# Token products of the batch after next, in thirds, in the late score slots of a fused audio-tower kernel

## The chip, the cores and the metric

One core of a Trainium2 chip runs the whole program. The metric is the device time of one execution in microseconds, the median over runs.

## The reference, cut to what matters

```python
def _L0_tok_ref(input, W, b):            # (8, 750, 256) -> (8, 744, 256)
    offsets = [0, 3, 6]
    x = jnp.concatenate([input[:, o:o + 744, :] for o in offsets], axis=-1)
    return jnp.einsum('btd,od->bto', x, W) + b

h = _L0_tok_ref(x, L0_tok_W, L0_tok_b)
h = h + _L0_attn_ref(_layernorm(h), Wk, Wq, Wv, Wp, bp)   # 16 causal heads of 16
h = h + _L0_ffn_ref(_layernorm(h), w1, b1, w2, b2, wr, br) # 4 experts, top 2, gelu
```

There are eight batches of 744 rows and 256 features. Each gets the token layer, a layer norm, causal attention with its projection, a second layer norm, a gate that picks two of four experts, and the experts. All rows are gathered by expert, so the experts run after all batches.

## The kernel before

A batch's 744 rows are six tiles of 124 (`NT`, `TT`), its 16 heads four groups of four (`NG`). Matrix products in float32 are made of three products of rounded parts (`split_product`).

**The token product** of one tile (`tok`) is 18 matmuls with 260 columns each, over parts `xp` of the input and `tokw` of the weights. VectorE adds the bias into `h1` and takes the statistics. The parts of the input are made from `xraw` by GpSimd (`x`: a copy and a subtraction for each of two halves). From `h1` come, in this order, the norm's factors on GpSimd (`norm`), six normalized tiles on ScalarE (`xn`), four turns (`turn`: three transposes on TensorE, a copy on ScalarE, a subtraction on VectorE), three additions of the output bias on GpSimd (`bias`), and eight key/query products (`qk`: six matmuls with 372 columns, a copy on ScalarE, a remainder on VectorE, two steps on GpSimd, a store by SyncE). SyncE then loads the stacks `kst` and `qst` of each group from memory (`load_stack`, `late_stack`).

**Attention** has two streams of work. `mx` products give each row's maximum, reduced by VectorE out of two banks (`mxb`); `st` products give the scores, which ScalarE exponentiates out of two banks (`stb`). After groups of scores GpSimd masks the edge and TensorE makes the products with the values (`pv`). The row sums and the outputs are then moved by DMA (`fold`), VectorE takes the reciprocal of the sums (`recip`), SyncE spreads it (`spread_out`, `spread_in`), GpSimd scales (`scale`) and TensorE projects (`proj`). A second norm (`norm2`, `scale2`), the gate (`gate`, `count`, `place`) and twelve scatters of rows (`scatter`) follow.

**What sets the order.** `body_events` writes the order by hand: a body of one batch has 104 score slots, one for each `st`; a slot has one score product and about one max product, and `put(s, ...)` places everything else beside slot `s`. Each engine goes through the same list in order and does its share, so what waits holds up all that follows on its engine. A body for batch `b` runs the attention of `b`, the late part (`recip`, `proj`, gate, scatters) of `b - 1`, and the early part of `a = b + 1`. `front_events` is the early part of batch 0 before the first body; its last entries are 39 max products. After the eighth body the experts run.

The side products (`tok`, `turn`, `qk`, `v`, `proj`, ...) share two PSUM banks, `pab`, which `bank_table` deals out in turn.

Lines of the profile that matter here: 1360 (matmuls of `split_product`), 1382 (turn), 1428 (`mx`), 1447 (`st`), 1472 (`pv`), 1408 (`proj`) on TensorE; 1030 and 1032 (token bias and statistics), 1044 (turn), 1052 (key/query remainder), 1065 and 1068 (max reductions), 1094 (reciprocal) on VectorE; 867 (exponential), 878 (`xn`) on ScalarE; 679 and 682 (`x`), 708 (scatter), 719 (mask) on GpSimd.

Of the kernel before, what the change touches and what calls it, by code (L numbers as in the profile page):

```python
# [66 lines left out]
PB = 3  # L67

# [20 lines left out]
def front_events():  # L89

    for i in range(NT):
        yield "tok", i
# [24 lines left out]
def body_events(first, last):  # L117
# [11 lines left out]
    for i in range(NT):  # L129
        put(5 + i, "v", i)  # L130
        if not last:
            put(11 + 2 * i, "tok", i)
        if not first:
            put(23 + 2 * i, "proj", i)
    if not first:
# [8 lines left out]
        put(36, "norm2", 0)  # L144
        for i, s in enumerate((39, 40, 42, 43, 45, 46)):
            put(s, "scale2", i)
        put(42, "h2_store", 0)
        for p, s in enumerate((48, 49, 51, 52)):
            put(s, "gate", p)
        put(54, "count", 0)  # L150
        put(55, "place", 0)
        put(56, "place", 1)
        for i, s in enumerate((58, 61, 64, 67, 71, 74, 78, 81, 84, 88, 91, 95)):
            put(57 + 2 * i if last else s, "scatter", i)
# [95 lines left out]
def over_batches(eng, emit):  # L250
# [3 lines left out]
    for b in range(NB):  # L254
        emit(bank_in_turn(body_events(b == 0, b == NB - 1)), b, b + 1)
# [77 lines left out]
def layer(nc, xT, tokWT, tokW, tokb, wkT, wqT, wvT, wpT, wp, bp, bcols, wr, br, wall, h1_s, qk_s, r_s, out, ws, xs, b1T, b2, base):  # L333
    with ExitStack() as es:
# [330 lines left out]
        def _(pool):  # L665
# [3 lines left out]
            def emit(events, b, a):  # L669
                for kind, n in events:  # L670
                    if kind == "x":
                        c, step = divmod(n, 2)
                        if n == 0:
                            pool.wait_ge(x_loaded, (a + 1) * (16 * KC))
                            if a:
# [916 lines left out]
```

## Time and profile before

| | us |
|---|---|
| median of 3 runs | 1689.45 |
| lowest, highest | 1686.09, 1692.04 |
| the profiled execution | 1681.01 |
| its span, first to last instruction | 1679.3 |
| front, to the first exponential | 95.88 |
| body 0 | 107.71 |
| body 5 (slots 0 to 103) | 115.01 |
| body 7, the last | 110.40 |
| experts | 666.25 |

Bodies begin with the exponential of their slot 0. In body 5 slot 11 is at 682.43 us, slot 23 at 703.39, slot 35 at 717.34, slot 59 at 747.69, slot 74 at 763.24, and body 6 begins at 787.25. In the last body slots 11 and 23 are at 912.94 and 927.26; in body 0 slots 11, 23 and 35 at 106.70, 126.89 and 138.92. In the rows, a number in square brackets is the idle time of the engine before the instruction, with what ended it. PEclk is the share of TensorE's full clock that was granted.

### The profile page before, as it was taken

The page shows a single profiled execution, that of the slowest core. Times are in us where ns is not written, and L with a number is a line of the kernel's source. Part 1 is how long each engine was busy: PE and PEld are TensorE (multiplying, and loading weights), DVE is VectorE, ACT ScalarE, POOL GpSimd, SP SyncE. Part 2 cuts the span into 40 slices and gives each one's busy share as a digit, 9 for nine tenths or more (in the row PEclk, how much of TensorE's full clock was granted, in tenths as well). Part 3 has the DMA queues.
Part 4 walks back from the last instruction along what each step waited for, and adds up shares of the span by engine and source line. Part 5 has one row for each costly group of instructions (what it writes and reads, how often), then busy time and mean ns, then how long its engine had stood idle before and what let it go on. Part 6 is the DMA issues. An engine that isn't in the chain of part 4 may idle for free.

```text
span 1679.3 us, 33288 instructions
## 1 busy us (share of the span) xinstructions
PE 1505.8 (90%) x10648; PEld 1177.2 (70%) x10648; DVE 1060.4 (63%) x3397; ACT 747.0 (44%) x1560; POOL 831.7 (50%) x928
## 2 busy tenths in 40 slices
PE   6698998997998988989988878899999999999997
PEld 5475575564664754755745426889999999999997
DVE  2466777686677687677776732755565555555553
ACT  1126645554565455456455541433333333333332
POOL 5315436646446457457364351355645444444444
PEclk9679999998998999999999878999999999999999
DMA  3613636636536456457266872555564554564560
GB/s 112 159 50 111 146 105 167 158 102 167 135 112 166 126 145 161 125 150 165 80 171 163 243 214 93 172 167 188 190 211 169 175 199 168 171 211 155 168 207 30
DMA packets 167548, 256.24 MB, mean 153 GB/s; under 512 B 31060, under 2 KB 98574, under 8 KB 167376
## 3 DMA queue, kind: packets, MB, share of 16 engines
q1 hardware_dynamic: 108816, 166.66, 34.4%
q10 hardware_dynamic: 34944, 50.34, 10.0%
q0 software_dynamic: 23616, 37.12, 7.8%
q8 instruction: 87, 1.43, 0.4%
q14 instruction: 85, 0.70, 0.1%
HBM read 173.92 MB, written 75.29 MB: 148 GB/s over the span
## 4 chain that ended last, share of the span: by engine, by line
PE 61%; issue 12%; DVE 12%; DMA 5%; ACT 4%; SPq 3%; POOL 3%; ACTq 0%; DVEq 0%; POOLq 0%
PE yb L1540 14%; PE l1b L1524 14%; PE pab L1360 9%; PE pvb L1472 7%; PE mxb L1428 6%; PE stb L1447 5%; DVE unused L1065 4%; DMA qst<-negp 2%; PE pab L1408 1%; SPq L599 1%; PE rb L1489 1%; ACT parts L941 1%; ACT hf L974 1%; POOL xs L708 1%; ACT prob L867 1%
## 5 line engine op out<-in xcount | busy, mean ns | idle before, releaser
L867 ACT ACTIVATE prob<-stb 124x496 f32<-124x496 f32 (+2 forms) x832 | 398.9, 505 | 368.9 <-PE stb L1447 351.0
L1065 DVE CUSTOM_DVE_ANT_0 unused<-mxb,mask_row 124x372 bf16<-124x372 f32 (+4 forms) x768 | 350.9, 484 | 79.4 <-PE mxb L1428 76.5
L1428 PE MATMUL mxb<-kst,qst 96*124 96x372 bf16 (+4 forms) x1024 | 312.2, 337 | 80.2 <-DVE mxp L1065 56.7
L1540 PE MATMUL yb<-w2p,hp 128*128 x2448 | 333.7, 281 | 12.1 <-DVE yo L1315 12.1
L1524 PE MATMUL l1b<-x2T,w1s 128*128 128x384 f32 x1632 | 338.8, 343 | 1.2 <-DVE x2T L1269 1.2
L1447 PE MATMUL stb<-qst,kst 99*124 99x372 bf16 (+4 forms) x1024 | 306.9, 333 | 32.8 <-ACT prob L867 18.5
L1540 PEld LDWEIGHTS yb<-w2p,hp 128*128 128x128 f32 x2448 | 319.3, 189 | 22.7 <-issue 22.6
L974 ACT ACTIVATE hf<-l1b,b1c 128x384 f32<-128x384 f32 x272 | 158.1, 581 | 344.6 <-PE l1b L1524 337.8
L1524 PEld LDWEIGHTS l1b<-x2T,w1s 128*128 128x128 f32 x1632 | 276.6, 190 | 1.5 <-DVE x2T L1269 1.4
L1428 PEld LDWEIGHTS mxb<-kst,qst 96*124 96x124 bf16 x1024 | 136.8, 142 | 168.0 <-DVE mxp L1065 105.2
L1301 DVE CAST hp<-hf 128x384 fp32r<-128x384 f32 x272 | 106.2, 391 | 230.5 <-ACT hf L974 225.1
L719 POOL TENSOR_SCALAR_AFFINE_SELECT prob<-prob 124x496 f32<-124x496 f32 x192 | 118.0, 623 | 268.9 <-ACT prob L867 267.8
L1447 PEld LDWEIGHTS stb<-qst,kst 99*124 99x124 bf16 x1024 | 133.4, 140 | 163.3 <-ACT prob L867 86.8
L708 POOL DMA_INDIRECT xs<-xrow,place x96 | 132.4, 1380 | 120.2 <-issue 120.2
L1472 PE MATMUL pvb<-prob,vaug 124*17 124x372 f32 (+2 forms) x2304 | 188.8, 444 | 2.9 <-POOL prob L719 2.9
L1303 DVE TENSOR_TENSOR hp<-hf,hp 128x384 fp32r<-128x384 f32 x272 | 164.0, 603 | 9.4
L780 POOL DMA_INDIRECT acc<-out,xg x102 | 105.8, 1037 | 110.2 <-DMA out<-acc,xg 89.1
L1068 DVE TENSOR_REDUCE mxp<-mxb 124x1 f32<-124x372 f32 (+1 forms) x256 | 129.9, 508 | 45.9 <-PE mxb L1428 42.7
L786 POOL TENSOR_TENSOR acc<-acc,yo 128x256 f32<-128x256 f32 x102 | 84.4, 847 | 146.6 <-DVE yo L1315 118.5
L789 POOL DMA_INDIRECT out<-acc,xg x102 | 104.4, 1024 | 26.3 <-issue 20.7
L1360 PE MATMUL pab<-tokw,xp 128*124 128x260 f32 x864 | 117.2, 291 | 0.0
L1360 PEld LDWEIGHTS pab<-tokw,xp 128*124 128x124 f32 x864 | 109.2, 187 | 1.1
(182 smaller groups left out, 1492.7 us busy)
## 6 DMA issues: line engine op xcount, KB each, us to landing
w1s<-ws SPq DMA_DIRECT2D x34, 2048.0 KB, 8.8
qk_s<-parts SPq DMA_DIRECT2D x64, 279.0 KB, 3.6
xg<-xs SPq DMA_DIRECT2D x34, 396.0 KB, 8.2
kst<-qk_s SPq DMA_DIRECT2D x32, 279.0 KB, 3.8
qst<-qk_s SPq DMA_DIRECT2D x32, 279.0 KB, 5.3
wraw<-in_w_all ACTq DMA_DIRECT2D x32, 256.0 KB, 4.1
ws<-whi ACTq DMA_DIRECT2D x32, 256.0 KB
ws<-wlo ACTq DMA_DIRECT2D x32, 256.0 KB
```

The costliest lines, as they stand in the source:

```text
L708: pool.indirect_dma_start(out=xs, out_offset=bass.IndirectOffsetOnAxis(ap=place[:, k, i:i + 1].bitcast(u32), axis=0), in_=xrow[:, i, :], i ...
L867: act.activation(dst, src, ACT.Exp, scale=DH ** -0.5).then_inc(exp_done, 1)
L974: act.activation(hf[:, n % HFB, :], l1b[n % L1B][:, 0:TILE], ACT.Gelu, bias=b1c[:, bass.ds(owners[t] * NM + m, 1)]).then_inc(gelu_done, 1)
L1065: done = dve.tensor_tensor_reduce(out=unused[:, n % 2, e * w:(e + 1) * w], in0=src, in1=mask_row[:, T - w:T], scale=1.0, scalar=-3.0e38, o ...
L1068: done = dve.tensor_reduce(top, src, AX.X, ALU.max)
L1303: dve.tensor_tensor(hp[1][:, n % HPB, :], hf[:, n % HFB, :], hp[0][:, n % HPB, :].bitcast(fp32), ALU.subtract).then_inc(h_split, 1)
L1360: done = nc.tensor.matmul(out, lhs[x][c], rhs[w][c], start=(n == 0), stop=(n == len(steps) - 1))
L1428: done = nc.tensor.matmul(out, qst[g % NG][0:ROWS, h + e, TT * i:TT * i + TT], kst[g % NG][0:ROWS, h + e, k0:k0 + w], start=True, stop=True)
L1447: done = nc.tensor.matmul(out, kst[g][:, h, TT * j:TT * j + TT], qst[g][:, h, q0:q0 + w], start=True, stop=True)
L1472: done = nc.tensor.matmul(pvb[2 * DH * h:2 * DH * h + DH + 1, s, q0 - s * HALF:q1 - s * HALF], vaug[:, j, HG * (g % NG) + h, :], p, start= ...
L1524: done = nc.tensor.matmul(l1b[n % L1B][:, 0:TILE], w1s[t % 2][:, w, c, 128 * m:128 * m + 128], x2T[x][:, t % 2, c, :], start=(k == 0), sto ...
L1540: done = nc.tensor.matmul(yb[i][:, 0:D], hp[x][:, n % HPB, 128 * i:128 * i + 128], w2p[w][:, bass.ds(owners[t], 1), m, :], start=(m == 0 a ...
```

## The change

A body makes the token products of batch `b + 2` where it made those of `b + 1`. They stand in slots 59 to 94 and no longer in 11 to 21, and each of the six is cut into three parts of six matmuls in three neighbouring slots; the three parts keep one bank. What hangs on them in a body moves forward: the norm from slot 22 to 1, its six tiles from 24 to 34 to 11 to 16, the turns to 14 to 18, the key/query products from 38 to 47 and 59 to 68 to 21 to 50. The conversions of the input (`x`) move from slots 2 to 8 to 36 to 48 and work for batch `b + 2`. Projections start at slot 27 and no longer at 23, and the second norm, the gate and the scatters stand one to three slots later. Bodies 6 and 7 have no token products (`ahead`). The front makes those of batch 1 too: four between its last four key/query products, two after the max products of group 0. Its input is converted by ScalarE and VectorE (`x_top_early`, `x_split_early`).

```diff
+TOK_PARTS = 3
+TOK_SLOT = (59, 66, 73, 83, 86, 92)
@@ front_events
+    yield "x_top_early", 1
+    yield "x_split_early", 1
     for n in range(8):
         yield "qk", n
-        if n in (5, 7):
-            yield "load_stack", n - 5
-            yield "load_stack", n - 4
-    yield from mx_events(0, NMX + LEAD)
+        if n in (3, 5):
+            yield "load_stack", n // 2 - 1
+        if n >= 4:
+            for part in range(TOK_PARTS):
+                yield "tok", (1, n - 4, part)
+    yield "x_load", 2
+    yield "load_stack", 2
+    yield "load_stack", 3
+    yield from mx_events(0, NMX)
+    for i in (4, 5):
+        for part in range(TOK_PARTS):
+            yield "tok", (1, i, part)
+    yield from mx_events(NMX, NMX + LEAD)
@@ body_events
-        if not last:
-            put(11 + 2 * i, "tok", i)
         if not first:
-            put(23 + 2 * i, "proj", i)
+            put(27 + 2 * i, "proj", i)
+        if ahead:
+            for part in range(TOK_PARTS):
+                put(TOK_SLOT[i] + part, "tok", (1, i, part))
...
-        for p in range(2 * KC):
-            put(2 + 2 * p, "x", p)
-        put(22, "norm", 0)
+        if ahead:
+            for p in range(2 * KC):
+                put(36 + 4 * p, "x", p)
+            put(53, "x_load", 2)
+        put(1, "norm", 0)
         for i in range(NT):
-            put(24 + 2 * i, "xn", i)
-        for n, s in enumerate((30, 32, 35, 36)):
+            put(11 + i, "xn", i)
+        for n, s in enumerate((14, 15, 17, 18)):
             put(s, "turn", n)
-        for p, s in enumerate((35, 36, 37)):
+        for p, s in enumerate((17, 18, 19)):
             put(s, "bias", p)
-        put(53, "h1_store", 0)
-        for n in range(4):
-            put(38 + 3 * n, "qk", n)
-            put(59 + 3 * n, "qk", n + 4)
-        put(51, "load_stack", 0)
-        put(72, "load_stack", 1)
-        put(35, "x_load", 1)
+        put(35, "h1_store", 0)
+        for n, s in enumerate((21, 25, 29, 33, 38, 42, 46, 50)):
+            put(s, "qk", n)
+        put(41, "load_stack", 0)
+        put(62, "load_stack", 1)
@@ split_product
                 steps = [(c, x, w) for c in range(len(lhs[0])) for x, w in ((0, 0), (0, 1), (1, 0))]
-                for n, (c, x, w) in enumerate(steps):
+                each = len(steps) // parts
+                for n in range(part * each, (part + 1) * each):
+                    c, x, w = steps[n]
```

TensorE in body 1, slots 11 to 13, before (`pab` with `tokw` is a token product, `mxb` a max product, `stb` a score product, `pvb` a product with the values):

```order
L1447 MATMUL stb<-qst,kst 124x310
L1428 MATMUL mxb<-kst,qst 124x372
L1360 MATMUL pab<-tokw,xp 124x260 x18
L1447 MATMUL stb<-qst,kst 124x310
L1428 MATMUL mxb<-kst,qst 124x248 x2
L1472 MATMUL pvb<-prob,vaug 17x372 x8
L1447 MATMUL stb<-qst,kst 124x310
L1428 MATMUL mxb<-kst,qst 124x248 x2
L1360 MATMUL pab<-tokw,xp 124x260 x18
```

And after, slots 11 to 14:

```order
L1489 MATMUL stb<-qst,kst 124x310
L1470 MATMUL mxb<-kst,qst 124x372
L1489 MATMUL stb<-qst,kst 124x310
L1470 MATMUL mxb<-kst,qst 124x248 x2
L1514 MATMUL pvb<-prob,vaug 17x372 x8
L1489 MATMUL stb<-qst,kst 124x310
L1470 MATMUL mxb<-kst,qst 124x248 x2
L1489 MATMUL stb<-qst,kst 124x310
L1470 MATMUL mxb<-kst,qst 124x124 x4
L1424 MATMUL pab<-ident,xn 128x124 x3
```

The two token products are gone from these slots, and the first turn stands in slot 14.

TensorE in body 1, slots 59 to 61, before (`pab` with `qkvw` last is a key/query product):

```order
L1447 MATMUL stb<-qst,kst 124x372
L1428 MATMUL mxb<-kst,qst 124x496
L1360 MATMUL pab<-xnT,qkvw 128x372 x6
L1447 MATMUL stb<-qst,kst 124x310
L1428 MATMUL mxb<-kst,qst 124x372
```

And after:

```order
L1489 MATMUL stb<-qst,kst 124x372
L1470 MATMUL mxb<-kst,qst 124x496
L1398 MATMUL pab<-tokw,xp 124x260 x6
L1489 MATMUL stb<-qst,kst 124x310
L1470 MATMUL mxb<-kst,qst 124x372
L1398 MATMUL pab<-tokw,xp 124x260 x6
```

Thirds of a token product stand in neighbouring slots where one key/query product stood.

VectorE in body 1 around the reciprocal (line 1094) of slot 10, before:

```order
L1094 RECIPROCAL invs<-sums 48x124
L1065 ISA unused,mxp<-mxb,mask_row 124x372
L1065 ISA mxp 124x1
L1030 TENSOR_TENSOR h<-pab,tokb_row 124x260
L1032 BN_STATS stats<-h 124x6
L1065 ISA unused,mxp<-mxb,mask_row 124x248
```

And after, where it is line 1130:

```order
L1130 RECIPROCAL invs<-sums 48x124
L1101 ISA unused,mxp<-mxb,mask_row 124x372
L1101 ISA mxp 124x1
L1101 ISA unused,mxp<-mxb,mask_row 124x248
```

The reciprocal keeps its place among the max reductions, and the token product's evacuation behind it is gone.

## Rows read from the trace of the kernel before

**Rows 1.** The page: busy times of the engines, and the last chain by engine.
```profile
PE 1505.8 (90%) x10648; PEld 1177.2 (70%) x10648; DVE 1060.4 (63%) x3397; ACT 747.0 (44%) x1560; POOL 831.7 (50%) x928
...
PE 61%; issue 12%; DVE 12%; DMA 5%; ACT 4%; SPq 3%; POOL 3%; ACTq 0%; DVEq 0%; POOLq 0%
```

**Rows 2.** Windows: length, then PE, PEld, DVE, ACT, POOL busy, PEclk, DMA.
```profile
0.00:95.88 95.88, 61.67 (x259) 45.75 (x260) 40.66 (x121) 12.95 (x23) 40.76 (x56) 0.75 0.50 129
95.88:203.59 107.71, 98.33 (x730) 64.89 (x729) 74.59 (x277) 59.76 (x132) 39.86 (x54) 0.96 0.36 99
...
672.24:787.25 115.01, 103.73 (x779) 67.49 (x778) 86.24 (x325) 63.24 (x139) 64.58 (x74) 0.97 0.55 143
...
902.65:1013.05 110.40, 91.49 (x576) 44.58 (x580) 56.83 (x231) 56.66 (x121) 44.45 (x55) 0.80 0.76 215
```

**Rows 3.** Windows of body 5, cut at slots 11, 23, 35, 59, 74.
```profile
672.24:682.43 10.19, 10.19 (x85) 7.99 (x85) 6.36 (x22) 7.08 (x18) 9.00 (x9) 1.00 0.75 175
682.43:703.39 20.96, 20.40 (x175) 17.52 (x175) 13.73 (x46) 5.84 (x14) 3.72 (x4) 1.00 0.29 82
703.39:717.34 13.95, 12.98 (x97) 8.52 (x96) 12.14 (x44) 9.92 (x22) 6.14 (x9) 1.00 0.46 113
717.34:747.69 30.35, 25.22 (x167) 14.35 (x167) 23.74 (x100) 17.01 (x39) 15.26 (x20) 0.89 0.60 165
747.69:763.24 15.55, 13.59 (x96) 8.89 (x95) 11.66 (x47) 8.39 (x21) 13.66 (x16) 1.00 0.62 172
763.24:787.25 24.01, 21.34 (x166) 10.22 (x166) 18.60 (x70) 15.00 (x32) 16.80 (x19) 1.00 0.64 152
```

**Rows 4.** Windows: slots 11 to 22 of bodies 7 and 0, 23 to 34 of 0.
```profile
912.94:927.26 14.32, 11.09 (x66) 5.50 (x64) 10.02 (x35) 6.12 (x13) 4.50 (x5) 0.76 0.43 126
106.70:126.89 20.19, 20.18 (x174) 17.30 (x173) 12.05 (x45) 5.85 (x13) 2.01 (x3) 1.00 0.12 42
126.89:138.92 12.03, 9.27 (x72) 4.49 (x72) 8.32 (x32) 9.42 (x22) 5.72 (x8) 1.00 0.12 44
```

**Rows 5.** Timeline (start, us, engine, line): VectorE in body 5; VectorE, TensorE in body 7.
```profile
685.73 0.92 DVE L1094 RECIPROCAL invs<-sums 48x124 f32<-48x124 f32 x1 [3.77 <-issue]
...
916.23 0.92 DVE L1094 RECIPROCAL invs<-sums 48x124 f32<-48x124 f32 x1 [3.74 <-issue]
...
917.61 0.67 PE L1428 MATMUL mxb<-kst,qst 96*124 96x248 bf16 x2 [2.70 <-DVE mxp L1065]
```

**Rows 6.** Timeline of TensorE in body 5: first and last score product of three runs.
```profile
676.74 0.32 PE L1447 MATMUL stb<-qst,kst 99*124 99x372 bf16 x1
...
681.95 0.29 PE L1447 MATMUL stb<-qst,kst 99*124 99x310 bf16 x1
...
773.43 0.34 PE L1447 MATMUL stb<-qst,kst 99*124 99x310 bf16 x1 [0.22 <-ACT prob L867]
...
775.25 0.30 PE L1447 MATMUL stb<-qst,kst 99*124 99x310 bf16 x1
...
777.72 0.30 PE L1447 MATMUL stb<-qst,kst 99*124 99x310 bf16 x1
...
781.36 0.38 PE L1447 MATMUL stb<-qst,kst 99*124 99x372 bf16 x2
```

**Rows 7.** Groups by line, VectorE in body 5: busy us, mean ns, idle before.
```profile
L1052 DVE TENSOR_TENSOR rest<-pab,parts 128x372 f32<-128x372 f32 x8 | 4.4, 545 | 6.6 <-ACT parts L941 6.6
...
L1044 DVE TENSOR_TENSOR xnT<-pab,xnT 128x372 fp32r<-128x372 f32 x4 | 2.2, 540 | 0.4 <-ACT xnT L935 0.4
```

**Rows 8.** Groups by line, whole span: 48 token products, 64 key/query products.
```profile
L1360 PE MATMUL pab<-tokw,xp 128*124 128x260 f32 x864 | 117.2, 291 | 0.0
...
L1360 PE MATMUL pab<-xnT,qkvw 128*128 128x372 f32 x384 | 85.6, 363 | 3.4 <-DVE rest L1052 2.7 <-DVE xnT L1044 0.6
```

**Rows 9.** Timeline of TensorE in the front: the first max products.
```profile
69.83 0.88 PE L1428 MATMUL mxb<-kst,qst 96*124 96x372 bf16 x2 [9.23 <-DMA qst<-qk_s]
```

**Rows 10.** Timeline of TensorE in body 5, beside the gate.
```profile
738.65 0.34 PE L1428 MATMUL mxb<-kst,qst 96*124 96x310 bf16 x1 [1.66 <-DVE mxp L1065]
```

More of the change, by code:

```diff
@@ L91, in front_events @@
     for i in range(NT):
-        yield "tok", i
+        for part in range(TOK_PARTS):
+            yield "tok", (0, i, part)
     yield "x_load", 1
@@ L114, in pv_events, with body_events @@
     yield NST * (g + 1) + PV_LAG + 1, ("pv_copy", g)
-def body_events(first, last):
+def body_events(first, ahead, last):
     beside = {}
@@ L130, in body_events @@
         put(5 + i, "v", i)
-        if not last:
-            put(11 + 2 * i, "tok", i)
         if not first:
-            put(23 + 2 * i, "proj", i)
+            put(27 + 2 * i, "proj", i)
+        if ahead:
+            for part in range(TOK_PARTS):
+                put(TOK_SLOT[i] + part, "tok", (1, i, part))
     if not first:
@@ L143, in body_events @@
         put(19, "late_stack", NG - 1)
-        put(36, "norm2", 0)
-        for i, s in enumerate((39, 40, 42, 43, 45, 46)):
+        put(39, "norm2", 0)
+        for i, s in enumerate((41, 42, 44, 45, 47, 48)):
             put(s, "scale2", i)
-        put(42, "h2_store", 0)
-        for p, s in enumerate((48, 49, 51, 52)):
+        put(44, "h2_store", 0)
+        for p, s in enumerate((50, 51, 53, 54)):
             put(s, "gate", p)
[L150 to L154, printed above, removed]
+        put(56, "count", 0)
+        put(57, "place", 0)
+        put(58, "place", 1)
+        for i, s in enumerate((60, 63, 66, 69, 72, 75, 79, 82, 85, 89, 92, 96)):
+            put(59 + 2 * i if last else s, "scatter", i)
     for g, s in ((0, 45), (1, 60), (2, 86)):
@@ L234, in bank_table @@
     table, used = {}, [0]
+    open_bank = [None]
     def emit(events, b, a):
         for kind, n in events:
-            if kind in HOLDERS:
+            if kind == "tok" and n[2]:
+                table[kind, b, a, n] = open_bank[0]
+                if n[2] == TOK_PARTS - 1:
+                    open_bank[0] = None
+            elif kind in HOLDERS:
                 table[kind, b, a, n] = used[0] % PAB
+                assert open_bank[0] != used[0] % PAB
+                if kind == "tok":
+                    open_bank[0] = used[0] % PAB
                 used[0] += 1
@@ L672, in emit @@
                         c, step = divmod(n, 2)
+                        t = a + 1 if a else 0
                         if n == 0:
[L674 to L677 removed]
+                            pool.wait_ge(x_loaded, (t + 1) * (16 * KC))
+                            if t:
+                                pool.wait_ge(tok_full, t * NT)
                         if step == 0:
@@ L872, in emit @@
                             act.dma_start(xraw[:, c, :], xT[a + n, 128 * c:128 * c + 128, :]).then_inc(x_loaded, 16)
+                    if kind == "x_top_early":
+                        act.wait_ge(x_loaded, (n + 1) * (16 * KC))
+                        act.wait_ge(tok_full, n * NT)
+                        for c in range(KC):
+                            act.activation(xp[0][:, c, :], xraw[:, c, :], ACT.Copy).then_inc(x_top, 1)
                     if kind == "xn":
```

49 lines of the change are left out of this document (29 added, 20 removed).

## The prediction

> **What bounds the kernel now.** I read the page first [rows 1]: TensorE is busy for 90% of the span and the chain that ended last lies on PE for 61% of it, with VectorE next. That is an average over unlike stages, so the windows over the stages come second [rows 2]: the front (95.88 us, PE busy 61.67), a first body (107.71), six bodies with a full load (body 5: 115.01, PE 103.73, DVE 86.24), the last body (110.40) and then 666 us of experts, which the change doesn't touch. Third come the windows inside body 5, cut at the slots where the change moves work [rows 3]. The reader is to see three kinds of stretch. Slots 11 to 22 (682.43 to 703.39) are PE-bound: 20.40 of 20.96 busy, DVE only 13.73. Slots 23 to 34 are nearly so. From slot 35 to the end PE idles 5.1 + 2.0 + 2.7 us, while DVE has 54.0 us of work in 69.9 us: a slot that has only its score and its max product goes at DVE's pace. PE idles 11.3 us in the body. The change issues the same number of matmuls, so whatever it gains is idle time of PE, and whatever it loses is new idle time.
>
> **What stands under the token products now.** VectorE reaches the reciprocal of the previous batch at slot 10 and waits there for a DMA, 3.77 us in body 5 [rows 5], with the max reductions queued behind it. In body 5 PE works through that wait, since token product 0 (18 matmuls) is issued at slot 11. The last body has no token products and shows what is under them: DVE waits 3.74 us, and PE stands still for 2.70 us until a max bank is free [rows 5]. Slots 11 to 22 take 14.32 us there against 20.96 us in body 5 [rows 3, 4]. So taking out token products that keep PE busy for 2.44 us each (117.2 / 48), 14.6 us in all [rows 8], gives back 6.64 us.
>
> **The change, term by term, in a body like body 5.**
> Slots 0 to 10: PE has no idle time in 10.19 us [rows 3]. The four x conversions leave GpSimd and the norm comes in; PE sees neither. 0.
> Slots 11 to 22: six token products go; six norm activations, four turns and one key/query product come. The reciprocal starts 13.5 us into body 5 and 13.6 us into the last body [rows 5], whatever PE did, so it can't move. From its start to slot 23 the last body needs 927.26 - 916.23 = 11.0 us, of which most is DVE work. To that come four turn evacuations of 0.54 us and one remainder of 0.545 us on DVE [rows 7], 2.7 us; the activations of the first three norm tiles lie under the wait. Slot 23 then begins at 13.5 + 11.0 + 2.7 = 27.2 us in place of 31.15: -4.0 us. The bounds are -6.6 (the new work hides fully, as in the last body) and -2.5 (TensorE at its lower clock as well).
> Slots 23 to 34: two projections and two turns go elsewhere, three key/query products of about 1.3 us (85.6 / 64) come [rows 8]. PE has 12.98 of 13.95 us now; by my count it gets about 0.6 more. +0.6 (0 to +1.5).
> Slots 35 to 58: projections come in for turns, four key/query products stand there as before. The last one is now beside the gate work, under which PE stood for 1.66 us [rows 10]. PE has 5.1 us idle there [rows 3]. -0.3 (-2 to +1.5).
> Slots 59 to 103: four key/query products go. Their 1.34 us of busy time each overlap the neighbours a little at both ends; I take 1.25, so -5.0 us. Eighteen thirds of six matmuls over 260 columns come. The nearest row for such a slot is one with a value product, also six matmuls, over 256 columns: from 676.74 to 681.95 there are five slots, 1.04 us each [rows 6]. Slots with nothing beside them take (775.25 - 773.43) / 4 = 0.46 us in one run and (781.36 - 777.72) / 6 = 0.61 us in another [rows 6]; I take 0.53. A third adds 0.51 us, eighteen 9.2 us. The sum is +4.2; I take 0.3 off for waits of PE that lie there now: +3.9. The lower bound is that all 4.6 us of idle time are filled, 14.6 - 5.0 - 4.6 = +5.0, less what PE shows as busy in a DVE-bound slot only because its two matmuls stand apart, so +3; the upper bound is that nothing hides, 14.6 - 5.0 = +9.6.
> One body: 0 - 4.0 + 0.6 - 0.3 + 3.9 = +0.2; five of them (bodies 1 to 5) +1.0 us.
>
> **Body 0** has no reciprocal to wait for. Its slots 11 to 22 take 20.19 us, PE-bound [rows 4]. Without the token products they are like its slots 23 to 34, which hold the six norm tiles, two turns and no projection and take 12.03 us [rows 4]; with two more turns, a key/query product and the negation of the maxima I take 14: -6.2. The later stretches lose the norm tiles there and the turns after them and get three products: -2.5. The thirds cost +3.9. Together -4.8 us (-8 to 0).
> **Body 6** loses its token products and gets none. Slots 11 to 58 give -3.7 as above, slots 59 to 103 lose the key/query products, -4.8. GpSimd has 30 us of work in the last two stretches [rows 3] and the masks queue behind its scatters, so I give 1.5 back: -7.0 us (-10 to -3).
> **Body 7** only shifts its projections and gates by two to four slots: 0 (-2 to +2).
> **The front** gets six token products for batch 1, 14.6 us of PE time. Four of them stand between key/query products, where PE waits 9.23 us for the stack of group 0 [rows 9] and a few us more for banks: hidden, with what is late next the same stack, which is loaded a little earlier. The two copies on ScalarE and two subtractions on VectorE stand where both wait for the first key/query product. The other two products, 4.8 us, come between the maxima of groups 0 and 1, a DVE-bound run; two full max banks cover 1.1 us of them. With 2 us from the earlier stack: +1.5 us (0 to +6).
>
> **Sum.** +1.0 - 4.8 - 7.0 + 0 + 1.5 = -9.3 us, against the profiled execution, whose own time is 1681.0 us (span 1679.3). The median of the runs shown is 1689.45, 8.4 us above it. I put the change on the median: 1680 us, 0.55% faster. A measurement of this kernel can tell about 0.3%, 5 us.
>
> **Weighed against the skill.** The granted clock of the last body's slots 11 to 22 is 0.76, a stretch of the 1.2 GHz level in 2.4 GHz, right after the 2.70 us stop; in body 5 the same slots have 1.00 [rows 3, 4]. The Trainium skill, TensorE: Matmul & The Clock Gate, section "Why this matters for your kernels", says to leave no idle gaps between bursts of matmuls since the clock falls back. By that rule, the trace agrees, the change brings the lower clock to slots 11 to 22 of bodies 1 to 6, which is rival B.
>
> **Rivals.**
> A, slower: a third costs its full PE time. If a slot with a third isn't 1.04 us but PE's time on top of the plain slot, because each third starts behind a max bank that isn't free or holds its bank over three slots, slots 59 to 103 cost +9.6 and not +3.9 in six bodies: +34 us, to 1714. Half of it still gives 1697. It decides against the change from about +5.5 us in that stretch. For it speaks that PE is already 21.34 of 24.01 us busy from slot 74 on; against it the value-product slots. Chance 0.17 for over half of it.
> B, no change or a little slower: slots 11 to 22 run DVE-bound and at the lower clock, and the scores and turns there cost PE double. 14.32 x (1 - 0.76) x 2 = 6.9 us at half speed cost 3.4 us of PE time at most, of which about 2 shows, in six bodies: +12, to 1692. For it speaks the 0.76; against it that the last body's 14.32 us already contain it. Chance 0.15.
> C, faster: GpSimd has 13.66 of 15.55 us of work in slots 59 to 73 [rows 3]; the key/query parts leave it there, masks come earlier, and thirds fill waits that I left in. -1.5 us more in each of six bodies: 1670. Chance 0.22.
> D, the products move and PE's sum of idle time stays: what slots 11 to 22 give back, later slots take, and the front costs its upper bound. 1688. Chance 0.10.
> The forecast, within 5 us of 1680, has 0.36.
>
> **How the numbers follow.** Faster by over 0.3% (below 1684.4) are most of the forecast, all of C, and a bit of D and B: 0.56. Within 0.3% are B's larger part, D and the forecast's upper edge: 0.25. Slower (over 1694.5) is A with a bit of B: 0.19. The range runs from C with both bodies 0 and 6 at their better bound (1663) to half of A with a little of B (1701).
>
> **What would show it.** In the changed profile, bodies 1 to 5 should be within 3 us of their old length, body 6 shorter by some 7 and body 0 by some 5 us. DVE should still wait some 3.7 us for the reciprocal, and PE stand for about 2.7 us at slot 13 of every body from 1 to 6. Slot 23 should begin 27 us into a body, and slots 59 to 103 take 43 to 44 us where they took 39.56. The first max product should start no later than 70 us. If slots with a third take more than 1.1 us, A is at work; if the clock is low for more than one stretch in a body, B. The prediction is wrong if the reciprocal's wait has gone, or the front grew by over 6 us.

## The result, and the profile after

The changed kernel takes 1718.19 us (median of 4 runs, 1710.34 to 1727.71), the kernel before 1689.18 (4 runs): ratio 1.019, 95% interval 1.016 to 1.022. It is slower, clear of noise, where the forecast was 0.55% faster, and it lies outside the range, 17 us above its upper end.

The page after, busy times of the engines and the last chain by engine:

```profile
span 1708.6 us, 33288 instructions
...
PE 1515.1 (89%) x10648; PEld 1192.4 (70%) x10648; DVE 1092.3 (64%) x3399; ACT 753.3 (44%) x1562; POOL 831.4 (49%) x924
...
PE 62%; DVE 12%; issue 12%; ACT 4%; POOL 4%; DMA 3%; SPq 2%; ACTq 1%; DVEq 0%; POOLq 0%
```

Against [rows 1] VectorE has 32 us more of work with two instructions more: the same operations have become longer. The page doesn't tell where the 29.3 us of span went. Windows do, with the columns of [rows 2]: the front, body 0 and body 5, then body 5 cut at slots 11, 23, 35, 59, with slots 35 to 46 and 47 to 58 also apart, and at 74:

```profile
0.00:103.42 103.42, 74.22 (x367) 59.93 (x368) 47.95 (x143) 14.62 (x25) 39.03 (x55) 0.82 0.49 127
103.42:209.23 105.81, 96.15 (x729) 64.66 (x727) 75.61 (x276) 60.70 (x132) 41.12 (x55) 0.96 0.37 100
696.61:816.00 119.39, 103.49 (x779) 68.77 (x779) 91.66 (x325) 64.05 (x140) 64.72 (x74) 0.96 0.51 132
696.61:706.90 10.29, 10.29 (x85) 8.08 (x86) 6.48 (x22) 7.11 (x19) 6.36 (x7) 1.00 0.82 188
706.90:723.72 16.82, 12.00 (x84) 7.63 (x83) 12.39 (x39) 10.81 (x24) 6.75 (x6) 0.90 0.32 94
723.72:738.28 14.56, 14.21 (x104) 10.35 (x104) 10.89 (x34) 7.39 (x16) 8.41 (x12) 1.00 0.74 175
738.28:772.03 33.75, 25.87 (x169) 14.11 (x168) 26.44 (x94) 16.33 (x37) 18.21 (x23) 0.90 0.52 138
738.28:755.00 16.72, 13.73 (x92) 8.38 (x91) 12.41 (x53) 8.57 (x21) 10.11 (x13) 1.00 0.67 163
755.00:772.03 17.03, 12.14 (x79) 5.72 (x78) 14.04 (x41) 7.76 (x18) 8.11 (x10) 0.80 0.37 113
772.03:787.61 15.58, 14.21 (x114) 10.01 (x113) 13.44 (x55) 7.15 (x17) 8.75 (x8) 1.00 0.65 173
787.61:816.00 28.39, 26.91 (x232) 18.60 (x230) 22.02 (x85) 15.26 (x32) 16.23 (x18) 1.00 0.32 84
```

Against [rows 3] the reader is to see a body whose parts came out near the forecast but for slots 35 to 58. The same cuts of before for slots 35 to 46 and 47 to 58 are:

```profile
717.34:731.78 14.44, 12.65 (x90) 8.20 (x91) 11.73 (x53) 9.99 (x24) 8.95 (x12) 1.00 0.47 141
731.78:747.69 15.91, 12.57 (x79) 6.15 (x77) 12.01 (x47) 7.02 (x16) 6.31 (x9) 0.79 0.71 186
```

| body 5, us | before | change forecast | change measured |
|---|---|---|---|
| slots 0 to 10 | 10.19 | 0 | +0.10 |
| 11 to 22 | 20.96 | -4.0 | -4.14 |
| 23 to 34 | 13.95 | +0.6 | +0.61 |
| 35 to 46 | 14.44 | | +2.28 |
| 47 to 58 | 15.91 | | +1.12 |
| 35 to 58 together | 30.35 | -0.3 | +3.40 |
| 59 to 103 | 39.56 | +3.9 | +4.41 |
| sum | 115.01 | +0.2 | +4.38 |

Slots 35 to 58 miss by 3.7 us, the rest of the body by 0.5. The 29.3 us are 7.5 in the front, -1.9 in body 0, +23.1 in bodies 1 to 5 (7.2, 3.1, 4.6, 3.9 and 4.4; +1.0 was forecast for the five), -1.5 in body 6 and 2.0 from body 7 on. Over all eight bodies slots 35 to 58 are 23.8 us longer.

### The profile page after: what moved, and what is told of

It is laid out like the page before. It is cut to its first block, busy times and chain, and to the rows that moved or that the text cites. A ratio compares the mean times of both kernels' runs of the same rounds, so it can differ in the third digit from the quotient of the medians.

```text
span 1708.6 us, 33288 instructions
## 1 busy us (share of the span) xinstructions
PE 1515.1 (89%) x10648; PEld 1192.4 (70%) x10648; DVE 1092.3 (64%) x3399; ACT 753.3 (44%) x1562; POOL 831.4 (49%) x924
## 4 chain that ended last, share of the span: by engine, by line
PE 62%; DVE 12%; issue 12%; ACT 4%; POOL 4%; DMA 3%; SPq 2%; ACTq 1%; DVEq 0%; POOLq 0%
PE yb L1582 14%; PE l1b L1566 14%; PE pab L1398 8%; PE pvb L1514 8%; PE mxb L1470 7%; PE stb L1489 6%; DVE unused L1101 2%; PE pab L1450 2%; DVE mxp L1104 2%; PE rb L1531 1%; POOL xs L733 1%; ACT hf L1004 1%; DMA qst<-negp 1%; ACT prob L892 1%; DVE yo L1351 1%
## 5 line engine op out<-in xcount | busy, mean ns | idle before, releaser
L1470 PE MATMUL mxb<-kst,qst 96*124 96x372 bf16 (+4 forms) x1024 | 314.2, 341 | 101.4 <-DVE mxp L1101 55.7
L1489 PEld LDWEIGHTS stb<-qst,kst 99*124 99x124 bf16 x1024 | 137.7, 143 | 136.6 <-ACT prob L892 75.3
L1398 PE MATMUL pab<-tokw,xp 128*124 128x260 f32 x864 | 144.5, 311 | 2.2 <-DVE rest L1088 2.2
L1398 PEld LDWEIGHTS pab<-tokw,xp 128*124 128x124 f32 x864 | 123.0, 197 | 4.6 <-issue 2.4
```

Of the source, the lines that this page charges most:

```text
L1398: done = nc.tensor.matmul(out, lhs[x][c], rhs[w][c], start=(n == 0), stop=(n == len(steps) - 1))
L1470: done = nc.tensor.matmul(out, qst[g % NG][0:ROWS, h + e, TT * i:TT * i + TT], kst[g % NG][0:ROWS, h + e, k0:k0 + w], start=True, stop=True)
L1489: done = nc.tensor.matmul(out, kst[g][:, h, TT * j:TT * j + TT], qst[g][:, h, q0:q0 + w], start=True, stop=True)
```

## The first experiments: the reciprocal, the input parts, the pieces

What stands in the slots that miss? Two candidates: the gate's VectorE operations beside a GpSimd subtraction of the input parts, and the second norm of slot 39, for which ScalarE waits. Beside them a side question, the wait of the reciprocal. The timeline of the changed kernel shows the wait and the stop as forecast, VectorE first and then TensorE, in body 5:

```profile
710.17 0.92 DVE L1130 RECIPROCAL invs<-sums 48x124 f32<-48x124 f32 x1 [3.73 <-issue]
...
711.55 0.42 PE L1470 MATMUL mxb<-kst,qst 96*124 96x248 bf16 x2 [2.68 <-DVE mxp L1101]
```

**Input parts back at their old slots.**

```diff
-                put(36 + 4 * p, "x", p)
+                put(2 + 2 * p, "x", p)
```

> The changed kernel with the four input conversions of GpSimd back at slots 2, 4, 6 and 8 of a body (they still work for batch b + 2). Theory P: in slots 47 to 58 VectorE's small gate operations stand beside a GpSimd subtraction (the one of x at slot 48 takes 1.79 us, and the first gate operation 1.41 us where it took 0.21 before) and start their work when it ends, so the gate takes longer, the max reductions behind it come later and TensorE idles. With x gone from slots 36 to 48 the first gate operation falls to some 0.2 us, slots 47 to 58 get 0.7 to 1.5 us shorter in bodies 1 to 5, and the total falls by 4 to 8 us. Rival Q, the late part's own distances (norm2, its factors, scale2) are what slots 35 to 58 lose, and x is innocent: the gate operation stays long or its length doesn't matter, and the total moves by less than 2 us. Both expect slots 35 to 46 to stay long.

Measured: 1714.77 us, ratio 1.017 (1.0135 to 1.0205). The operation did get shorter. VectorE's gate rows, of the changed kernel first and then of this one (busy, mean ns of one); the other two rows read there as in the changed kernel:

```profile
L1151 DVE TENSOR_TENSOR logit<-mv,wr_sum 124x24 f32<-124x24 f32 x8 | 8.5, 1064 | 0.0
L1170 DVE TENSOR_TENSOR above<-above,level 124x96 f32<-124x96 f32 x8 | 8.4, 1051 | 0.3
L1164 DVE TENSOR_TENSOR above<-logit 124x96 f32<-124x96 f32 x8 | 6.2, 773 | 0.0
```

```profile
L1151 DVE TENSOR_TENSOR logit<-mv,wr_sum 124x24 f32<-124x24 f32 x8 | 4.6, 575 | 0.0
```

In the kernel before, line 1115 is the same operation as 1151, 1134 as 1170, 1128 as 1164:

```profile
L1134 DVE TENSOR_TENSOR above<-above,level 124x96 f32<-124x96 f32 x8 | 3.8, 474 | 0.3
L1128 DVE TENSOR_TENSOR above<-logit 124x96 f32<-124x96 f32 x8 | 2.5, 318 | 0.0
L1115 DVE TENSOR_TENSOR logit<-mv,wr_sum 124x24 f32<-124x24 f32 x8 | 1.7, 206 | 0.0
```

A tiny operation takes five times as long beside GpSimd's 1.80 us subtraction, and about half of what it gained goes when the subtraction goes. The Trainium skill, GPSIMD Engine Reference, section "Specifications", says that GpSimd shares its SBUF interfaces with VectorE and contends with VectorE instructions that have two SBUF inputs; the row of line 1151 agrees, 206, 1064 and 575 ns. But slots 47 to 58 of body 5 only fell from 17.03 to 16.96 us, and those of bodies 1 to 5 by 1.7 us together where theory P wanted 0.7 to 1.5 in each, so this isn't where most of the time is. The 3.4 us between the medians are within the noise.

**The reciprocal later**, so that VectorE has reductions to do while the DMA is under way.

```diff
-        put(10, "recip", -1)
-        put(11, "spread_out", -1)
-        put(14, "spread_in", -1)
+        put(14, "recip", -1)
+        put(15, "spread_out", -1)
+        put(17, "spread_in", -1)
```

> The changed kernel with the reciprocal of the previous batch at slot 14 in place of 10, its store at 15 and its load at 17. Theory: VectorE's wait of 3.7 us at slot 10, which the token products covered before, is now bare, and TensorE stands for 2.7 us in slot 13 of bodies 1 to 7. With four more slots of max reductions ahead of the wait, TensorE's stop of 2.7 us shrinks to under 1 us and slots 11 to 22 get 1.5 to 2.7 us shorter in each of bodies 1 to 7: total -10 to -18 us. Rival: slots 11 to 22 are bound by VectorE's work and the normalized tiles anyway, and only the place of the idle time moves: less than 4 us in all. Slots 23 to 58 should not move unless the scaled output then comes too late for the projections (slot 27), which would show as a wait for the load of the inverse sums.

Measured: 1693.52 us, ratio 1.0047 (1.002 to 1.0074), 24.7 us under the changed kernel and more than the 10 to 18 expected. Slots 11 to 22 of body 5, and the reciprocal, which no longer waits:

```profile
696.16:709.28 13.12, 10.56 (x84) 6.46 (x82) 11.07 (x39) 10.43 (x24) 6.92 (x7) 1.00 0.40 121
```

```profile
699.89 0.92 DVE L1130 RECIPROCAL invs<-sums 48x124 f32<-48x124 f32 x1
```

3.7 us less than the changed kernel's 16.82, and the granted clock is 1.00 for 0.90. TensorE's longest stop there is 1.02 us now, for 2.68. Bodies 1, 5 and 6 look like this. In bodies 2, 3 and 4 the same slots still take 16.23, 15.63 and 14.61 us at granted clocks of 0.79, 0.78 and 0.88, body 4 with the same stop of 1.02 us: the lower clock doesn't follow from that stop alone, and no run isolates why it stays there. The saving is real, but of a price that the forecast had counted; it isn't the unforeseen loss.

**The second norm's pieces two slots later.**

```diff
-        for i, s in enumerate((41, 42, 44, 45, 47, 48)):
+        for i, s in enumerate((43, 44, 46, 47, 49, 50)):
```

> The changed kernel with the six activations of the second norm at slots 43, 44, 46, 47, 49, 50 in place of 41 to 48. Theory Q: since the norm's factors are asked for at slot 39 and used at slot 41, two slots later and not three as before, ScalarE stands at slot 41 for the power on GpSimd (1.34 us), with the exponentials behind it; that is the 2.2 us that slots 35 to 46 gained in bodies 1 to 7. With two more slots in between, slots 35 to 46 get 1.5 to 2 us shorter in each of bodies 1 to 7, some of which slots 47 to 58 take back: total -6 to -12 us. Rival: VectorE is the engine that is late there (it waited 1.7 us for the first key/query remainder of slot 38), and the time stays within 2 us.

Measured: 1711.78 us, ratio 1.0148 (1.0117 to 1.018). The time fell by 6.4 us, the low end of what was expected. Slots 35 to 46 fell by 0.71 us in bodies 4 to 6, under half of the 1.5 to 2 expected, and slots 47 to 58 took back 0.3 of it in bodies 4 and 5; over eight bodies slots 35 to 46 fell by 3.5 us. The wait is part of the loss, not all.

**The kernel before with only its late part moved**: projections from 27, second norm at 39, pieces from 41, gate from 50, counts, places and scatters, as the change has them; no token product moves.

> The kernel before, with one part of the change: projections from slot 27 on, second norm at 39, its activations at 41 to 48, gate at 50 to 54, count 56, place 57 and 58, scatters one or two slots later; token products, turns and key/query products stay. Theory Q: the closer distances of the second norm cost by themselves, some 1 to 2 us in slots 35 to 46 of bodies 1 to 7, total +5 to +12 us over the kernel before. Rival P: they only cost together with the products that the change moves beside them, and this kernel takes the time of the kernel before within 4 us.

Measured: 1722.51 us, ratio 1.0202 (1.0161 to 1.0243): 35 us slower than its own base (1687.11), three times and more of the 5 to 12 expected. Slots 35 to 58 of its eight bodies are 22.1 us longer than before, where the changed kernel's are 23.8. The move of the token products is not needed for the loss there. The shift that came with it, which the forecast gave -0.3 us a body, is enough. Here it also makes slots 59 to 103 longer, by 18 us in all, which no run explains.

## Which part of the shift, and what the rest is worth

**The whole late part back, in the changed kernel.**

```diff
-            put(27 + 2 * i, "proj", i)
+            put(23 + 2 * i, "proj", i)
...
-        put(39, "norm2", 0)
-        for i, s in enumerate((41, 42, 44, 45, 47, 48)):
+        put(36, "norm2", 0)
+        for i, s in enumerate((39, 40, 42, 43, 45, 46)):
...
-        for p, s in enumerate((50, 51, 53, 54)):
+        for p, s in enumerate((48, 49, 51, 52)):
```

> The changed kernel with the late part at its old slots: projections from 23, the second norm at 36, its pieces from 39, the gate from 48, count and places from 54, scatters from 58. Theory S (the shift of the late part is the unforeseen loss): slots 35 to 46 give back their 16.2 us over eight bodies, 47 to 58 some 3 more, 23 to 34 gain up to 3 for the projections; sum -15 to -25 us against the changed kernel, 1693 to 1703 us. Rival T (the loss in slots 35 to 58 comes from the key/query products and the x parts that stand beside the gate, whatever the late part's slot): the late part only changes places with them, -5 to +5 us, 1713 to 1723.

Measured: 1697.55 us, ratio 1.0066 (1.0045 to 1.0086), 20.6 us less. Slots 35 to 46 of body 5 stand 0.1 us below the kernel before, 23 to 34 at +2.9 (+1.8 in bodies 1 to 4). Theory S holds for slots 35 to 46 and for the sum. Slots 47 to 58 keep 1.1 to 1.5 us over the kernel before in bodies 1 to 5, so there T isn't refuted.

**The same with the late reciprocal.**

> The same, and the reciprocal at slot 14 with its moves at 15 and 17. If both causes are separate, their savings add: 24.7 us (measured for the reciprocal alone) and 15 to 25, so 1668 to 1680 us, faster than the kernel before (1687). Rival: with the projections at slot 23 again the later reciprocal makes them wait, since the scaling behind it ends later too; then slots 23 to 34 lose 1 to 2 us in each of seven bodies and the time is 1680 to 1690.

Measured: 1677.63 us, ratio 0.9954 (0.9939 to 0.9968). The two savings nearly add, 40.6 us together for 20.6 and 24.7 apart, and this version is faster than the kernel before.

**The front's last two token products as thirds** between the max products.

```diff
-    yield from mx_events(0, NMX)
-    for i in (4, 5):
-        for part in range(TOK_PARTS):
-            yield "tok", (1, i, part)
-    yield from mx_events(NMX, NMX + LEAD)
+    for n in range(2 * TOK_PARTS):
+        yield from mx_events(6 + 3 * n, 9 + 3 * n) if n else mx_events(0, 9)
+        yield "tok", (1, 4 + n // TOK_PARTS, n % TOK_PARTS)
+    yield from mx_events(24, NMX + LEAD)
```

> The changed kernel with the front's last two token products spread as thirds between the max products of groups 0 and 1, three max products apart. Theory: as in a body a third costs 0.5 us there, 3 us in all where the two whole products cost 6.4 us; front -3.4 us, bodies unchanged, 1714 to 1716 us. Rival: each third costs its whole 0.8 us and the wait of the first bank, front within 1 us of the changed kernel's.

Measured: 1716.2 us, ratio 1.0182 (1.0156 to 1.0207). In the profile the front is 2.8 us shorter, 100.6 us. But in the other versions with the changed kernel's front it takes 103.0 to 105.2, and in those with the thirds below 101.4, 104.4, 103.3 and 101.5, so a saving of up to 3 us is likely and not shown; in the medians 2 us can't be told from nothing.

**Whole token products** in place of thirds (`TOK_PARTS = 1`).

> The changed kernel with each token product whole, in the first of its three slots. Theory (thirds hide partly): a third adds 0.5 us to a slot, three of them 1.5; a whole product is 2.44 us of PE against two full max banks that cover 0.5 to 1.1 us, so it costs 1.3 to 1.9 us: between -1 and +2.5 us for slots 59 to 103 of a body, -6 to +15 us in all, 1712 to 1733. Rival A of the prediction (a third holds its bank over three slots and costs its full time or more): whole products are cheaper, -5 us or more in slots 59 to 103 of each body, 1690 or less.

Measured: 1744.44 us, ratio 1.0344 (1.0313 to 1.0376), 26 us over the changed kernel and beyond both expectations. Slots 59 to 73 and 74 to 103 of body 5:

```profile
798.03:816.10 18.07, 17.16 (x127) 12.44 (x127) 13.17 (x56) 7.05 (x16) 8.69 (x8) 0.94 0.60 154
816.10:848.27 32.17, 28.40 (x219) 17.05 (x217) 21.70 (x84) 15.01 (x31) 16.18 (x17) 0.95 0.32 81
```

50.24 us against 39.56 before; with the forecast's own -5.0 for the key/query products a whole product costs (10.68 + 5.0) / 6 = 2.6 us, and thirds (4.41 + 5.0) / 18 = 0.52 each. No run shows the -5.0. Slots 74 to 103 need no such term, since no key/query product left them: three whole products make them 32.17 - 24.01 = 8.16 us longer, 2.7 each and more than the 2.44 us that one keeps TensorE busy, and eleven thirds 28.39 - 24.01 = 4.38 us, 0.40 each. Rival A is refuted, and the thirds save over 1 us a product. Full max banks hid nothing of a whole one.

**Projections alone back** (`put(23 + 2 * i, "proj", i)`).

> The changed kernel with only the projections back at slots 23 to 33; the second norm stays at 39 and its pieces from 41, the gate at 50. Theory N (slots 35 to 46 are long since the second norm stands at 39, right behind the value product and key/query product of slot 38, with its pieces two slots behind it): the +2.3 us of slots 35 to 46 stay in bodies 1 to 7 within 0.8 us; slots 23 to 34 grow by 1.2 us as with the whole late part back, 1714 to 1724 us. Rival Q (they are long since the last projections stand in them, at 35 and 37): +2.3 falls to 0 or below, and the time is 1700 to 1706.

Measured: 1717.56 us, ratio 1.0178 (1.014 to 1.0216). Slots 35 to 46 keep +1.4 to +3.3 in bodies 1 to 7. It isn't the projections.

**Gate, counts, places and scatters alone back** (from 48, 54, 55 and 58).

> The changed kernel with only gate, count, places and scatters back at 48 to 95; projections, second norm and pieces as in it. Theory N: slots 35 to 46 keep their +2.3 us, slots 47 to 58 change by under 1 us each way, 1710 to 1720 us. Rival G (the gate's place beside the last key/query product at 50 is the loss of the shift): slots 35 to 58 give back 2 to 3 us a body, 1698 to 1704 us.

Measured: 1707.01 us, ratio 1.0135 (1.0094 to 1.0177). Slots 35 to 46 keep +2.3 in bodies 4 to 6, and 47 to 58 change by under 0.4 us in bodies 1 to 5. Rival G's place is wrong. The medians differ by 11.2 us, the profiled executions by 5.2, of which 3.5 lie in slots 35 to 58, mostly of bodies 2 and 6, and body 6 loses its part again in other slots. The rest isn't located, and the cause of this saving stays open.

What is left is the second norm's own slot. ScalarE, group of the first normalized pieces (line 916), over the whole span: busy, mean, idle before. The changed kernel, then the kernel before, then the version with the pieces two slots later:

```profile
L916 ACT ACTIVATE xrow<-res,shift,rstd 124x256 f32<-124x256 f32 x48 | 27.5, 595 | 20.1 <-POOL shift L727 20.1
```

```profile
L886 ACT ACTIVATE xrow<-res,shift,rstd 124x256 f32<-124x256 f32 x48 | 28.3, 598 | 1.4 <-POOL shift L702 1.4
```

```profile
L916 ACT ACTIVATE xrow<-res,shift,rstd 124x256 f32<-124x256 f32 x48 | 28.7, 606 | 1.4 <-POOL shift L727 1.4
```

The wait of 20.1 us is there in every version with the norm at 39 and the pieces from 41, and in none with the norm at 36. It is also gone in the third row, with the norm at 39 and the pieces from 43, and that version gained little: the row finds the chain but doesn't price it. The timeline of the changed kernel in body 5, slots 38 to 41, shows the chain:

```profile
742.62 1.28 PE L1398 MATMUL pab<-xnT,qkvw 128*128 128x372 f32 x6
...
744.45 0.55 DVE L1088 TENSOR_TENSOR rest<-pab,parts 128x372 f32<-128x372 f32 x1 [1.69 <-ACT parts L971]
...
745.57 0.51 DVE L1141 BATCH_NORM_AGGREGATE mv<-stats 124x2 f32<-124x6 f32 x6
...
746.11 0.44 DVE L1143 TENSOR_SCALAR shift<-mv 124x6 f32<-124x6 f32 x1
746.47 0.16 DVE L1144 TENSOR_SCALAR veps<-mv 124x6 f32<-124x6 f32 x1
...
746.70 1.34 POOL L725 TENSOR_TENSOR rstd<-veps,power 124x6 f32<-124x6 f32 x1 [0.18 <-DVE veps L1144]
...
748.12 0.20 POOL L727 TENSOR_TENSOR shift<-shift,rstd 124x6 f32<-124x6 f32 x1
...
748.35 0.60 ACT L916 ACTIVATE xrow<-res,shift,rstd 124x256 f32<-124x256 f32 x1 [2.75 <-POOL shift L727]
...
748.86 0.56 ACT L892 ACTIVATE prob<-stb 124x496 f32<-124x496 f32 x1
```

VectorE stands idle for 1.69 us in slot 38, since TensorE is at its value and key/query products. The norm's eight VectorE operations come after that, in slots that go at VectorE's pace, and from their first to ScalarE's piece it takes 748.35 - 745.57 = 2.8 us, with the next exponential queued behind the piece. Before, slot 36 came ahead of that idle time:

```profile
719.80 0.51 DVE L1105 BATCH_NORM_AGGREGATE mv<-stats 124x2 f32<-124x6 f32 x6
...
722.08 0.20 POOL L702 TENSOR_TENSOR shift<-shift,rstd 124x6 f32<-124x6 f32 x1
...
723.67 0.60 ACT L886 ACTIVATE xrow<-res,shift,rstd 124x256 f32<-124x256 f32 x1
```

**One number: the second norm at slot 37.**

```diff
-        put(39, "norm2", 0)
+        put(37, "norm2", 0)
```

> The changed kernel with the second norm at slot 37, right behind the last projection, in place of 39. Theory C (its chain over VectorE, GpSimd and back takes some 3.5 us; at 39 it starts after slot 38, which is 3.3 us long for its value and key/query products, and ScalarE waits for it in slot 41 with the exponentials behind; at 37 it lies under slot 38): slot 41 falls from 3.70 to 1.5 us or less and slots 35 to 46 by 1.7 to 2.3 us a body, 12 to 18 us in all, 1700 to 1706 us. Rival (the work of that chain costs its time wherever it stands, or the wait moves into slot 38): slots 35 to 46 change by less than 0.8 us a body, 1713 to 1718.

Measured: 1700.85 us, ratio 1.0079 (1.005 to 1.0107), 17.3 us less for one slot number; over the eight bodies slots 35 to 46 are 14.4 us shorter. Slots 35 to 46 and 47 to 58 of body 5, and ScalarE's group:

```profile
729.72:744.61 14.89, 13.51 (x92) 8.46 (x91) 12.24 (x53) 8.67 (x20) 10.11 (x13) 1.00 0.64 156
744.61:761.23 16.62, 11.73 (x79) 5.80 (x78) 14.04 (x41) 7.74 (x19) 8.11 (x10) 0.79 0.45 139
```

```profile
L916 ACT ACTIVATE xrow<-res,shift,rstd 124x256 f32<-124x256 f32 x48 | 27.5, 594 | 2.6 <-POOL shift L727 1.4 <-issue 1.1
```

16.72 has become 14.89, against 14.44 before. Slot 41 falls from 3.69 to 1.23 us in bodies 1 to 6, as theory C wanted. It also sheds light on the pieces' run, where slot 41 fell just as far, but slot 42 rose from 1.32 to 2.91 us: taking the wait alone away gave 0.71 us. With the norm under slot 38 slot 42 takes 1.96, the sum is 1.83, and VectorE's idle time in slot 38 falls from 1.69 to 0.86 us. The further 1.1 us match the norm's VectorE work itself, 0.51 + 0.44 + 0.16, which slot 38 now covers; no run takes the two parts apart. Theory C holds.

**The kernel before with the late reciprocal**, as a control.

> The kernel before with the reciprocal at slot 14 and its moves at 15 and 17, nothing else. Theory (there the wait lies under PE's token products, so the reciprocal's slot is worth nothing): bodies 1 to 6 within 0.5 us, body 7, which has no token products, 3 us shorter in slots 11 to 22, as it was with the changed kernel; 1682 to 1688 us. Rival (the late reciprocal is a gain of its own in every body): 15 us or more, 1672 or less, and the move of the token products would have no part in the gain of the joint version.

Measured: 1681.75 us, ratio 0.9979 (0.9959 to 0.9998). That is 5.4 us less. Bodies 1 to 6 win 0.6 to 1.0 us in slots 11 to 22, a little more than the 0.5 allowed; body 7 wins 3.0 there and loses 2.7 in slots 23 to 34. So most of the 24.7 us that the reciprocal's slot is worth in the changed kernel comes with the token products' move, which bares its wait.

**The late part back, the late reciprocal and the front's thirds** (e12 in the texts below).

> The changed kernel with the late part at its old slots, the reciprocal at 14, 15, 17 and the front's last two token products as thirds. Theory: the joint version without the front's thirds (0.9954 of the kernel before) and the 3 us that they saved in the front: 1674 to 1677 us, ratio 0.993 to 0.995. Rival: the front's 3 us are given back in body 0, whose first token and norm work starts earlier than what it waits for; 1677 to 1680.

Measured: 1680.12 us, ratio 0.9951 (0.9928 to 0.9974), at the rival's end; the front's thirds show nothing on top of the 0.9954 without them.

**Second norm at 37, reciprocal at 14, thirds in the front** (e14 below), projections and gate where the change put them.

> The changed kernel with the second norm at 37, the reciprocal at 14, 15, 17 and the front's thirds; projections and gate stay where the change put them. Theory: the three savings add (15, 24.7 and 3 us), and slots 23 to 34 keep the +0.6 us of the changed kernel where the version with the whole late part at its old slots had +1.8 to +3: 1670 to 1676 us. Rival: what the projections save in slots 23 to 34 they cost in 35 to 46 (slots 35 and 37 carry them): as e12, 1677 to 1683.

Measured: 1676.65 us, ratio 0.9928 (0.99 to 0.9956), 41.5 us under the changed kernel where the three savings add to 42.7. Slots 23 to 34 take 14.5 to 15.4 us in bodies 1 to 6, where they took 15.5 to 17.3 in e12 with the projections early; the intervals of the two versions overlap.

**The same with the gate and scatters at their old slots**, as in the run with those alone back (e10).

> e14 with gate, count, places and scatters at their old slots. Theory: as e10 against the changed kernel, 0 to -11 us against e14, from slots 59 to 73, where the masks queue behind the scatters on GpSimd: 1664 to 1675. Rival: e10's gain was that of the second norm's wait in other clothes; then e15 is within 3 us of e14.

Measured: 1672.85 us, ratio 0.9898 (0.9855 to 0.994), the fastest median, but the 3.8 us under the last are within the intervals, and its profiled execution isn't shorter.

**Or with the key/query products at 21, 24, 26, 29, 33, 38, 42, 46**, none beside the gate.

> e14 with the key/query products at 21, 24, 26, 29, 33, 38, 42, 46, so that none stands beside the gate at 50. Theory G2 (the product beside the gate is what holds slots 47 to 58 at +1.1 us): they fall by 1 to 2 us in bodies 1 to 6, and slots 23 to 34 grow by a product, 1.3 us at most, of which GpSimd and VectorE hide part: -5 to +3 us against e14. Rival: slots 47 to 58 stay within 0.5 us (GpSimd's parts and the x parts are what stretches the gate), and 23 to 34 grow: +3 to +9 us.

Measured: 1672.87 us, ratio 0.9906 (0.9874 to 0.9938). Slots 23 to 34 and 47 to 58 of body 5:

```profile
728.82:744.44 15.62, 11.23 (x73) 4.86 (x72) 12.57 (x40) 7.37 (x17) 6.73 (x8) 0.78 0.41 126
697.34:713.90 16.56, 15.36 (x109) 11.40 (x110) 11.49 (x35) 7.88 (x18) 9.70 (x14) 1.00 0.60 172
```

The gate's slots (the first row) fall below the kernel before (15.91) in body 5; over bodies 1 to 6 they are 0.8 to 2.6 us shorter than without this edit, and slots 23 to 34 1.2 to 2.1 longer. That the place beside the gate is the second part of the miss is argued and not isolated: this edit leaves slots 47 to 58 without any key/query product, while the kernel before has one there too, at slot 47, and the changed kernel at slot 50. What the product costs beside the gate, it costs about as much in another place.

## Why the prediction was wrong, step by step

**The term for slots 35 to 58 failed** (-0.3 a body, bounds -2 to +1.5; measured +3.4 in body 5 and +3.3 to +5.7 in bodies 1 to 6). The working counted the products that came and went and TensorE's idle time. Of the late part it took up only the gate beside the last product, and never the second norm and its pieces, although the change moves them. Of the 3.4 us, 1.83 are the norm's slot (shown by the one-number run); slots 47 to 58 add 1.1, and taking the key/query product out of them gives back 0.8 to 1.8 us in bodies 1 to 5, which fits but doesn't single out the gate. Body 7 was given 0 on the same ground and shows the same +2.07 in slots 35 to 46. Over all bodies 23.8 us lie there: some 5 of the 29 would be left without them.

**The front was mis-sized.** +1.5, at most +6; measured +7.5, past the 6 us that the prediction itself named as a sign of being wrong. The four hidden products did stay hidden, the first max product starts at 69.31 against 69.83 [rows 9], but the two between the maxima cost more than the 3.7 us given to them:

```profile
87.85 5.90 PE L1398 MATMUL pab<-tokw,xp 128*124 128x260 f32 x36
...
91.63 0.43 DVE L1066 TENSOR_TENSOR h<-pab,tokb_row 124x260 f32<-124x260 f32 x1 [2.58 <-PE pab L1398]
...
93.79 0.43 DVE L1066 TENSOR_TENSOR h<-pab,tokb_row 124x260 f32<-124x260 f32 x1 [1.27 <-PE pab L1398]
...
94.72 0.51 DVE L1072 BATCH_NORM_AGGREGATE mv<-stats 124x2 f32<-124x6 f32 x6
```

The two halves of that stretch as windows:

```profile
87.85:91.63 3.78, 3.78 (x23) 3.78 (x22) 1.09 (x11) 0.00 (x0) 0.00 (x0) 0.61 0.93 184
91.63:93.75 2.12, 2.12 (x19) 2.10 (x18) 0.85 (x2) 0.00 (x0) 0.00 (x0) 1.00 0.00 0
```

VectorE does reduce for 1.1 us under them, as assumed. But the products take 5.90 us and not 4.8, the first of them at a granted clock of 0.61, and VectorE stands for 2.58 and 1.27 us. It then has both tiles' bias and statistics (four operations of 0.43 us) and the norm's factors of batch 1 to work out before it reduces again, which the sum left out. The 2 us from an earlier stack came to 0.5.

**Body 6** gave -1.45 where -7.0 stood. Slots 35 to 58 are +3.3 there, a miss of 3.6. The rest is in slots 59 to 103, -0.9 for -3.3 after the allowance: with nothing put in place of the four key/query products slots 59 to 73 fell from 15.60 to 14.73 us only, at a granted clock of 0.71, where the kernel before had 1.00 in this stretch. Slots 74 to 103, which lost nothing, stayed.

```profile
891.33:906.06 14.73, 12.90 (x72) 5.78 (x71) 11.31 (x51) 6.93 (x17) 8.51 (x8) 0.71 0.68 182
906.06:929.95 23.89, 21.21 (x166) 10.19 (x165) 18.43 (x70) 15.01 (x32) 16.40 (x19) 1.00 0.41 98
```

No run isolates why. **Body 0** gave -1.9 for -4.8: slots 11 to 22 -7.1 (forecast -6.2) and the thirds' stretches +3.9, as forecast, but the slots between, forecast at -2.5, +2.0, with +2.5 in slots 23 to 34.

**What held.** Slots 11 to 22: -4.14 for -4.0 in body 5, -3.2 to -4.4 in bodies 1 to 6, with the reciprocal's wait at 3.73 and the stop at 2.68 us. Slots 23 to 34: +0.61 for +0.6, though +2.9 in body 1. Slots 59 to 103: 43.97 us, forecast 43 to 44. In this last sum luck had a part. Taking 0.40 for a third from slots 74 to 103 (an estimate), eighteen cost 7.2 and not 9.2 us, and the key/query products were worth some 2.8 and not 5.0: two terms missed in opposite ways. The slots with a third in one run, score products of TensorE:

```profile
795.37 0.37 PE L1489 MATMUL stb<-qst,kst 99*124 99x372 bf16 x1
...
801.74 0.29 PE L1489 MATMUL stb<-qst,kst 99*124 99x310 bf16 x1
```

Six slots in 6.37 us, 1.06 each; 1.04 was forecast from the value-product slots [rows 6]. Of the rivals, A's price was refuted. B came true in its sign: the clock of slots 11 to 22 is 0.90 in body 5 and in four others of bodies 1 to 6, without a loss against the forecast there; in body 3 it is 0.71 and the stretch 1.0 us longer. What decided wasn't on the list of rivals: a short chain over three engines that loses its cover.

## What to carry to other kernels

Where a change moves a list of events by one or two slots "with the rest", cost each moved event by what it waits for and what hides it, the small ones above all: a norm of 1.1 us of VectorE work, put behind a slot bound by TensorE rather than ahead of it, cost 17 us of 1700. Sum the idle time before one group of instructions over the whole span in both kernels (here 1.4 and 20.1 us): it finds such a chain in one row, but not its price, since the row fell to 1.4 us in the pieces' run too, and slots 35 to 46 of the eight bodies only by 3.5 us. A move that takes cover away from a wait is only finished when the waiting instruction has been moved too: the reciprocal four slots later gave 24.7 us. With both mended, and thirds in the front, the kernel takes 0.7% less time than the one before (0.9928, interval 0.99 to 0.9956), of which the late reciprocal alone gives 0.2% without the change.

## What the runs showed of the hardware

A VectorE operation of 124x24 with two operands took 0.21 us alone and 1.41 beside a GpSimd subtraction of 128x750, yet moving the subtraction brought the kernel's median down by 3.4 us only, within the noise. In slots 74 to 103 of body 5 six matmuls cut out of a token product cost 0.40 us, but eighteen in one piece 2.7 us, more than the 2.44 us that they keep TensorE busy. In the 16.8 us around a stop of 2.68 us TensorE's granted clock averaged 0.90. With the reciprocal later and stops of 1.02 us it was 1.00 in bodies 1, 5 and 6 and 0.88 in body 4, so the length of one stop doesn't settle it.
